# A selective scan inside a software pipeline of steps: its preparation in own buffers and in the experts' PSUM bank, batches spread over more steps, sums by four, softplus as one function

## The diff under test

The preparation (input product, convolution, step size, B and C rows, z gate) moves from banks 6 and 7 to bank 4, between two experts, and from `work` to the tiles `x_slots`, `h_s` and `step`. Room for them comes from `x_a` and `x_res` becoming one tile, `h_a` and `h_f` one, `y_b` and `y_f` one, and `th` single. The batches stand 27/8 steps apart instead of 21/8; fetches go on from one pair to the next; the order takes four channels' groups in turn; the sums take four batches at once. Softplus is one ScalarE function instead of Abs, Exp, Ln and five VectorE operations. The convolution's bias and factor 0.5 are folded into its weights. Nearly all of AT changes; its core for the scan:

```diff
-        SCAN, TURNED_S = 382, 3
+        SCAN = 388
-        FIRST, LAST = -96, STEPS * (PAIRS - 1) + 528
+        FIRST, LAST = -102, STEPS * (PAIRS - 1) + 538
-            s_turned_tensor=341, s_in_x_tensor=[342, 347], s_step_tensor=[356, 357], s_rows_tensor=358,
-            s_in_z_tensor=[361, 368], f_out_tensor=481,
-            s_store_sync=[368, 371], s_fetch_first_sync=371, s_fetch_sync=-5, s_sum_tensor=7
-            s_read_gpsimd=3, s_input_gpsimd=-4
+            s_turned_tensor=340, s_in_x_tensor=[348, 356], s_step_tensor=[364, 365], s_rows_tensor=374,
+            s_in_z_tensor=[390, 397], f_out_tensor=508,
+            s_store_sync=[372, 374], s_fetch_sync=-14, s_sum_tensor=6
+            s_read_gpsimd=4, s_input_gpsimd=-3
...
-        BATCH_AT = [21 * m // 8 for m in range(BATCHES)]
+        BATCH_AT = [27 * m // 8 for m in range(BATCHES)]
...
         def m_gate_tensor(pe, p, e):
+            if n >= GAP["turned"] and (n - GAP["turned"]) % NE == 0:
+                pe.wait_ge(n_h, (n - GAP["turned"]) // NE + 1)
+            for h in range(NH):
+                if n >= GAP["x"][h] and (n - GAP["x"][h]) % NE == 0:
+                    pe.wait_ge(s_cv, KC * (2 * ((n - GAP["x"][h]) // NE) + h + 1))
+            if n >= GAP["step"] and (n - GAP["step"]) % NE == 0:
+                pe.wait_ge(s_dt, NH * ((n - GAP["step"]) // NE + 1))
...
         def s_in_x_tensor(pe, p, h):
             pe.wait_ge(n_h, p + 1)
+            pe.wait_ge(m_b, experts_by(GAP["x"][h], p))
             if h:
                 pe.wait_ge(s_cv, KC * (2 * p + 1))
-            elif p:
-                pe.wait_ge(s_h, BATCHES * p)
-            nc.tensor.matmul(bank[6][:, :], win_t[:, h * P:(h + 1) * P], h_s, start=True, stop=True).then_inc(s_xz, 1)
+            nc.tensor.matmul(bank[4][:, :], win_t[:, h * P:(h + 1) * P], h_s[:, :], start=True, stop=True).then_inc(s_xz, 1)
...
+        def s_step_tensor(pe, p, h):
+            pe.wait_ge(s_xc, NH * (p + 1))
+            pe.wait_ge(m_b, experts_by(GAP["step"], p))
+            if h:
+                pe.wait_ge(s_dt, 2 * p + 1)
+            for k in range(NH):
+                last = nc.tensor.matmul(bank[4][:, :], w_dtx[:, k, h * P:(h + 1) * P], x_conv(p, k), start=(k == 0),
+                                        stop=(k == NH - 1))
+            last.then_inc(s_dtp, 1)
+
+        def s_step_scalar(act, p, h):
+            act.wait_ge(s_dtp, 2 * p + h + 1)
+            if h:
+                act.wait_ge(s_xc, NH * (p + 1))
+            nc.scalar.activation(dt_s[h], bank[4][:, :], ACT.Softplus, bias=b_dt[:, h:h + 1]).then_inc(s_dt, 1)
...
         def batch(m):
 
-            n = 2 * (m // 4) + m % 2
-            return n, ORDER[n], m // 2 % 2
+            n = 4 * (m // 8) + m % 4
+            return n, ORDER[n], m // 4 % 2
...
         def s_fetch_sync(sp, p, n):
+            sp.wait_ge(dt_out[n // 8], (n // 8 + 1) * 16 * (p + 1))
+            at = FETCHES * p + n - RING
+            if at >= 0:
+                done = BATCHES * (at // FETCHES) + last_batch_of(at % FETCHES) + 1
+                sp.wait_ge(s_dbx, done)
+                sp.wait_ge(s_da, done)
...
         def s_input_gpsimd(pool, p, m):
             if at >= HB:
-                pool.wait_ge(s_y, (at - HB) // 2 + 1)
+                pool.wait_ge(s_y, (at - HB) // 4 + 1)
...
         def s_sum_tensor(pe, p, m):
-            for k in (m - 1, m):
+            for k in range(m - 3, m + 1):
```

More of the change, by code:

```diff
@@ L47 @@
 HB = 6
+XSLOTS = 3
 RING = 4
@@ L158, in build @@
         ring = [cut((HB + 2 * k) * TOK, 2 * TOK).rearrange("p (r t) -> p r t", r=2) for k in range(RING)]
[L160 to L170, removed]
+        conv_s, conv_t = step[:, 0, :], step[:, 2, :]
+        dt_s = [step[:, 0, :], step[:, 2, :]]
+        dt_x = [step[:, 1, :], step[:, 0, :]]
+        gz_t = [step[:, 2, :], step[:, 1, :]]
         gate = sb("gate", [P, TILES, NE])
@@ L365, in build @@
+            f_root_gpsimd=517, s_step_vector=[364, 368],
         )
@@ L385, in expert_due, with before, gap, experts_by @@
             return (p, rest // EVERY) if rest % EVERY == 0 and 0 <= p < PAIRS else None
-        BATCH_AT = [21 * m // 8 for m in range(BATCHES)]
+        def before(at, st):
+            return max(0, min(PAIRS, (st - 1 - at) // STEPS + 1))
+        def gap(at):
+            return -((EXPERT + AT["m_gate_tensor"] - 1 - at) // EVERY)
+        GAP = dict(back=gap(AT["m_back_tensor"]), turned=gap(AT["s_turned_tensor"]), x=[gap(at) for at in AT["s_in_x_tensor"]],
+                   step=gap(AT["s_step_tensor"][1]), rows=gap(AT["s_rows_tensor"]), out=gap(AT["f_out_tensor"]),
+                   z=[gap(at) for at in AT["s_in_z_tensor"]])
+        def experts_by(k, p):
+            return min(NE * p + k, NE * PAIRS)
+        BATCH_AT = [27 * m // 8 for m in range(BATCHES)]
         def batch_due(lag, st):
@@ L482, in a_turned_scalar @@
                 act.wait_ge(a_q, p)
-            ln_out_scalar(act, LN_A, p, SA, CA, bank[3], h_a)
+            ended = before(AT["f_mix_tensor"], STEPS * p + AT["a_turned_scalar"])
+            if ended:
+                act.wait_ge(f_m, ended)
+            ln_out_scalar(act, LN_A, p, SA, CA, bank[3], h_x)
         def a_keys_tensor(pe, p):
             pe.wait_ge(a_h, p + 1)
-            nc.tensor.matmul(bank[3][96:128, :], wk_t[:, :], h_a[:, :], start=True, stop=True).then_inc(a_k, 1)
+            nc.tensor.matmul(bank[3][96:128, :], wk_t[:, :], h_x[:, :], start=True, stop=True).then_inc(a_k, 1)
         def a_keys_scalar(act, p):
@@ L498, in a_values_in_tensor @@
             for t in range(TILES):
-                last = nc.tensor.matmul(bank[3][:, t * KROWS:(t + 1) * KROWS], tile(h_a, t), wv_t[:, :], start=True, stop=True)
+                last = nc.tensor.matmul(bank[3][:, t * KROWS:(t + 1) * KROWS], tile(h_x, t), wv_t[:, :], start=True, stop=True)
             last.then_inc(a_v, 1)
@@ L511, in a_query_tensor @@
             for t in range(TILES):
-                last = nc.tensor.matmul(tile(bank[3], t), tile(h_a, t), wq_t[:, :], start=True, stop=True)
+                last = nc.tensor.matmul(tile(bank[3], t), tile(h_x, t), wq_t[:, :], start=True, stop=True)
             last.then_inc(a_q, 1)
@@ L616, in a_values_tensor @@
                 pe.wait_ge(a_y, 2 * p + 1)
-            if g == 3 and p >= 3:
-                pe.wait_ge(f_t, p - 2)
+            if g == 3:
+                ended = before(AT["f_back_tensor"], GROUP_STEPS * n + AT["a_values_tensor"])
+                if ended:
+                    pe.wait_ge(f_x3, ended)
             for kh in range(2):
@@ L660, in a_out_tensor @@
             pe.wait_ge(a_on, GROUPS * p + 2 * (b + 1))
-            if b and p >= 3:
-                pe.wait_ge(f_x, p - 2)
+            if b:
+                ended = before(AT["f_mix_tensor"], STEPS * p + AT["a_out_tensor"][b])
+                if ended:
+                    pe.wait_ge(f_t, ended)
             for g in range(G):
@@ L673, in a_back_tensor @@
             pe.wait_ge(a_y, 2 * p + 2)
+            ended = before(AT["f_end_tensor"], STEPS * p + AT["a_back_tensor"])
+            if ended:
+                pe.wait_ge(f_x, ended)
             back_tensor(y_a, bank[3], a_back)
@@ L680, in a_end_vector @@
                 dve.wait_ge(b_x, p - 1)
-            nc.vector.tensor_tensor(x1[:, p % 2, :, :], x_res[:, :, :], tokens(bank[3]), ALU.add).then_inc(a_res, 1)
+            nc.vector.tensor_tensor(x1[:, p % 2, :, :], x_in[:, :, :], tokens(bank[3]), ALU.add).then_inc(a_res, 1)
         def b_stats_vector(dve, p):
@@ L830, in m_gate_tensor @@
                 pe.wait_ge(b_h, p + 1)
[L831 to L834, removed]
+            if n >= GAP["back"] and (n - GAP["back"]) % NE == 0:
+                pe.wait_ge(b_x, (n - GAP["back"]) // NE + 1)
+            if n >= GAP["turned"] and (n - GAP["turned"]) % NE == 0:
[5 more added lines that the diff above has]
+                pe.wait_ge(s_dt, NH * ((n - GAP["step"]) // NE + 1))
+            if n >= GAP["rows"] and (n - GAP["rows"]) % NE == 0:
+                pe.wait_ge(s_bcc, (n - GAP["rows"]) // NE + 1)
+            if n >= GAP["out"] and (n - GAP["out"]) % NE == 0:
+                pe.wait_ge(f_y, (n - GAP["out"]) // NE + 1)
+            for h in range(NH):
+                if n >= GAP["z"][h] and (n - GAP["z"][h]) % NE == 0:
+                    pe.wait_ge(s_zg, 2 * ((n - GAP["z"][h]) // NE) + h + 1)
             if n:
@@ L842, in m_tanh_scalar @@
             act.wait_ge(m_g, n + 1)
-            if n >= 2:
-                act.wait_ge(m_a, n - 1)
-            nc.scalar.activation(th[:, n % 2, :], bank[4][:, :], ACT.Tanh, scale=0.5).then_inc(m_t, 1)
+            if n:
+                act.wait_ge(m_a, n)
+            nc.scalar.activation(th[:, :], bank[4][:, :], ACT.Tanh, scale=0.5).then_inc(m_t, 1)
         def m_silu_vector(dve, p, e):
@@ L877, in m_end_scalar @@
             act.wait_ge(m_w2, NE * (p + 1))
-            gate_scalar(bank[5], y_b, p, GB, b_y)
```

(125 more changed lines are left out.)

226 lines of the change are left out of this document (90 added, 136 removed).

## What the kernel has to compute

```python
xz = einsum('btd,ed->bte', x, W_in); x_inner, z = xz[..., :256], xz[..., 256:]
x_conv = silu(causal_conv4(x_inner, conv_w) + conv_b)
x_dbl = einsum('btd,ed->bte', x_conv, W_x)        # dt_low, B_ssm, C_ssm
dt = softplus(einsum('btr,dr->btd', dt_low, W_dt) + b_dt)
dA = exp(dt[..., None] * A)                       # A = -exp(A_log)
dBx = dt[..., None] * B_ssm[:, :, None, :] * x_conv[..., None]
h[t] = dA[t] * h[t - 1] + dBx[t]
y = einsum('btdn,btn->btd', h, C_ssm) * silu(z) + D_param * x_conv
out = einsum('btd,ed->bte', y, W_out)
```

## Where the time went without the edit

| | |
|---|---|
| median of 3 runs | 3093.99 us (3087.07 to 3099.05) |
| the profiled execution, its span | 3086.57 us, 3084.7 us |
| TensorE matmuls busy | 2578.7 us (84%) |
| VectorE busy | 2075.3 us (67%) |
| GpSimd busy | 1821.4 us (59%) |
| ScalarE busy | 1674.7 us (54%) |
| the chain that ended last | PE 34%, GpSimd 26%, issue 14%, VectorE 13%, ScalarE 6%, DMA 5% |

### Its profile

One profiled execution on the slowest core, in us unless ns is written; L12 is line 12 of the kernel. 1 busy time (PEld: TensorE's weight loads), 2 busy tenths in 40 slices (PEclk: granted clock), 3 DMA queues, 4 the chain that ended last, 5 costly groups with the idle time before them and its releaser, 6 DMA issues.

```text
span 3084.7 us, 36834 instructions
## 1 busy us (share of the span) xinstructions
PE 2578.7 (84%) x9792; PEld 1228.7 (40%) x9792; DVE 2075.3 (67%) x3274; ACT 1674.7 (54%) x4184; POOL 1821.4 (59%) x2311
## 2 busy tenths in 40 slices
PE   3789989889898988989898988989898988877643
PEld 2555444434343444434344444434344443322110
DVE  2345577676868677686867677686867768675644
ACT  1655655656565665656555665656565665533232
POOL 2012276583847577583847667484747657484946
PEclk9999999999999999999999999999999998988765
DMA  5333364554645464564646465564646455343332
GB/s 123 41 52 62 73 133 79 123 97 113 111 98 111 79 142 77 114 115 105 112 89 123 83 128 93 117 113 100 109 84 138 80 120 93 97 102 89 94 93 51
DMA packets 493115, 304.93 MB, mean 99 GB/s; under 512 B 347001, under 2 KB 413481, under 8 KB 492457
## 3 DMA queue, kind: packets, MB, share of 16 engines
q1 hardware_dynamic: 492908, 302.58, 48.5%
HBM read 242.21 MB, written 26.74 MB: 87 GB/s over the span
## 4 chain that ended last, share of the span: by engine, by line
PE 34%; POOL 26%; issue 14%; DVE 13%; ACT 6%; DMA 5%; SPq 2%; POOLq 0%; DVEq 0%; ACTq 0%
POOL work L1099 9%; POOL work L1110 9%; PE bank L566 6%; PE bank L856 4%; POOL zh L869 3%; PE bank L593 3%; PE bank L838 3%; DMA work<-dt_rows 3%; PE bank L621 2%; DVE work L1105 2%; PE bank L1122 2%; PE bank L874 2%; PE bank L970 2%; DVE nmax L573 2%; DMA dt_rows<-work 1%
## 5 line engine op out<-in xcount | busy, mean ns | idle before, releaser
L1105 DVE TENSOR_TENSOR_SCAN work<-bank,work 128x512 f32<-128x512 f32 x512 | 623.5, 1218 | 318.2 <-ACT bank L1087 183.8
L1110 POOL TENSOR_TENSOR work<-work,bc 128x512 f32<-128x512 f32 x512 | 658.2, 1287 | 139.1 <-DVE work L1105 138.1
L1099 POOL TENSOR_TENSOR work<-work,bc 128x512 f32<-128x512 f32 x512 | 652.1, 1274 | 123.2 <-DMA work<-dt_rows 99.7
L869 POOL TENSOR_TENSOR zh<-zh,w_bc 128x512 f32<-128x512 f32 x256 | 332.5, 1299 | 612.3 <-DVE zh L862 611.2
L583 ACT ACTIVATE probs<-bank,nmax 128x256 f32<-128x256 f32 x1024 | 474.3, 469 | 397.1 <-DVE nmax L573 396.6
L1087 ACT ACTIVATE bank<-work,neg_a 128x510 f32<-128x510 f32 x512 | 352.0, 688 | 463.4 <-DVE work L1105 454.1
L566 PE MATMUL bank<-ke,q_all 96*128 96x256 f32 x2048 | 557.4, 396 | 14.6 <-DMA q_all<-q_rows 14.6
L566 PEld LDWEIGHTS bank<-ke,q_all 96*128 96x128 f32 x2048 | 380.9, 197 | 227.8 <-issue 175.9
L573 DVE TENSOR_REDUCE nmax<-bank 128x2 f32<-128x512 f32 x512 | 348.5, 681 | 156.5 <-PE bank L566 143.6
L1122 PE MATMUL bank<-work,sel_d 128*32 128x512 f32 x1024 | 305.5, 678 | 110.4 <-POOL work L1110 110.4
L856 PE MATMUL bank<-h_b,w_t 128*128 128x512 f32 x512 | 301.7, 673 | 109.9 <-DVE zh L852 105.3
(11 more groups left out here) (203 smaller groups left out, 2763.4 us busy)
## 6 DMA issues: line engine op xcount, KB each, us to landing
work<-dt_rows SPq DMA_DIRECT2D x256, 512.0 KB
w_bc<-w_rows_d SPq DMA_DIRECT2D x256, 256.0 KB, 8.8
ke<-ke SPq DMA_DIRECT2D x128, 256.0 KB, 9.4
bc<-bc_rows SPq DMA_DIRECT2D x64, 256.0 KB
dt_rows<-work SPq DMA_DIRECT2D x32, 512.0 KB, 5.0
q_all<-q_rows SPq DMA_DIRECT2D x512, 8.0 KB
x_a<-in_x SPq DMA_DIRECT2D x16, 256.0 KB, 9.3
q_rows<-xn_a SPq DMA_DIRECT2D x16, 256.0 KB, 2.7
```

Source lines behind the costliest of these rows:

```text
L869: nc.gpsimd.tensor_tensor(zh[:, n % 3, :], zh[:, n % 3, :], w_bc[:, n % WB, :], ALU.mult).then_inc(m_p, 1)
L1099: nc.gpsimd.tensor_tensor(hb[at % HB], ring[n % RING][:, 1, :], bc[:, s, :], ALU.mult).then_inc(s_dbx, 1)
L1105: nc.vector.tensor_tensor_scan(hb[at % HB], bank[6][:, :], hb[at % HB], 0.0, ALU.mult, ALU.add).then_inc(s_h, 1)
L1110: nc.gpsimd.tensor_tensor(hb[at % HB], hb[at % HB], bc[:, SG + batch(m)[2], :], ALU.mult).then_inc(s_hc, 1)
```

## On the chip

New time over old: 0.9558, so faster.

| | median | ratio to before, 95% interval |
|---|---|---|
| before | 3092.9 us (3087.07 to 3099.05) | |
| after | 2956.78 us (2949.57 to 2962.1) | 0.9558 [0.953, 0.9586] |

A forecast was written before the change was run, and what follows sets the result against it. GpSimd's uneven scan work held the pair; after the change TensorE's 155 us would remain, 159 us a pair. 3094 - 208 (steady periods) - 44 (end) + 23 (steps, sums) = 2865 us, between 2770 and 2975.

The forecast's parts named there:

- the way to the other side: Shared bank: each handover stops TensorE for a round trip; eight stops of 3 us more give about 3140 us; slower 0.08.
- GpSimd holds the period: Steady pair of 175.33 us: scan products fill GpSimd in 88 of 128 steps and leave it nearly idle in the rest.
- VectorE loses some 8 us a pair: Steady pair: VectorE, busy 129.29 us before, loses some 8 us of work.
- TensorE's 155 us of work remain, most of its 20 us of idle time goes: 159 us a pair: Steady pair: TensorE's work remains, most idle time goes; 159 us a pair, 208 us less over 13 intervals.
- The routing stretch stays VectorE's: Routing stretch: VectorE, busy 27.93 of 32.00 us, still sets it, so some TensorE idle time stays.
- The two last pauses shrink from 47 and 41 to 22 us each: End without attention: GpSimd's two gaps without scan work shrink to about 22 us each, some 44 us less in all.
- Against it 15 us for more steps and 8 for the sums by four: Costs: 16 more program steps, about 15 us; six buffers make products wait in the last scans, 8 us.

## Review

### Why the prediction was right in its direction and too large in its size

**The main cause.** The kernel got faster because the scan's products, which are GpSimd's, no longer stand in 84 of a pair's 128 steps but in 108. GpSimd's empty pause between two scans fell from 52.8 to 19.6 us a pair and the pair's period from 175.4 to 165.1 us; 13 such periods are 133 us, and the medians differ by 136. The edit that shows it: a version of the changed kernel with the old order of batches and sums by two took 2925.85 us, and with the spacing and the steps tied to it put back, 3181.14 us. Own buffers and the experts' bank are what allows the spacing (in the old buffers the preparation waits for the scan before it), but they bring nothing alone: with the old spacing that kernel is 2.9% slower than the one before. The forecast had that price of the moved preparation only as the way to the other side. The 255 us overstate the spacing's worth against the kernel before, since the table of steps was laid out for the wider one and part of them only pays this price back. The kernel before with only the lighter softplus and convolution took 3063.04 us, so spacing and buffers together brought 137 us from there and the lighter work 29; the changed kernel's new order of batches and sums by four gave 31 back.

**Point by point.**
- *GpSimd holds the period, for it is full in one part and empty in the other.* Right, as above.
- *VectorE loses some 8 us a pair.* It lost 11 (128.5 to 117.2). With that alone in the kernel before the period fell by 1.8 us. A busy sum and a period that fall by the same amount proved nothing.
- *TensorE's 155 us of work remain, most of its 20 us of idle time goes: 159 us a pair.* This is the term that was most wrong. The period was 165.1 us, 6.1 more, 79 us over 13 periods. TensorE's idle time, which was to fall from 20 to 4 us a pair, was 18.0 us on average after the change and 19.4 before. The busy part, taken as fixed, fell instead, from 156.0 to 147.1 us a pair at the same granted clock of 0.96, and the sums by four account for that (305.5 us in the run before, 166.9 after, 8.7 a pair). With sums by two it was 151.6 us with 13.7 idle, at a granted clock of 0.99 and the same time of the kernel. So the forecast's split was wrong on both sides and its total came nearer than its parts. What filled the idle time was in part the fetches, which had no term: the new order by four channels' groups refills a ring slot within four batches (13.5 steps, 17.4 us), where the old one had six (15.75 steps), and the changed kernel's chain shows fetches of up to 19.17 us. With a quarter of each fetch's bytes the period was 160.7 us and the time 2890.01 us. That is close to the 159 by luck: it is made of 145.1 us busy and 15.6 idle.
- *The routing stretch stays VectorE's.* Right in kind: VectorE was busy 20.30 of 23.00 us there after the change, 27.93 of 32.00 before.
- *The two last pauses shrink from 47 and 41 to 22 us each.* They shrank further, to 17.7 and 16.4 us. The 47 was misread: it starts at a sum of TensorE, 3.6 us ahead of the end of GpSimd's last product, and the pause was 43.5 us.
- *Against it 15 us for more steps and 8 for the sums by four.* Wrong in kind and size. The last three scans took 141.4, 112.9 and 100.7 us instead of 114.3, 99.3 and 83.2, 58 us more, which ate the 51 us won in the pauses. With nothing but sums by two the last scan still took 100.7 us. The versions divide the 58 us. With own buffers and the moved preparation, but the old spacing, the old order and sums by two, the three took 127.7, 102.2 and 86.5 us, 20 us more than before. The wide spacing added 24 us (140.2, 111.1 and 89.3 us), where attention has no more work to put between the batches. The new order with its short room for a fetch, with sums by four, added the other 14, of which 11 in the last scan.
- *The way to the other side: each handover of the shared bank stops TensorE for a round trip.* It does so only briefly. Over the whole run TensorE stood 22.5 us for the convolution to leave the bank (16 times, 3.3 at most), 14.3 us for the z gate, 7.8 us for the softplus and 8.2 us for the experts to leave it to the z product, 3.3 us a pair in all; in the kernel before the convolution and the z gate alone, in banks 6 and 7, cost it 52.7 us. The least of it is where I had expected the most, at the two step products with the softplus and its table load. TensorE of the changed kernel in order of time:

```profile
1529.26 1.96 PE L1007 MATMUL bank<-x_slots,w_dtx 128*128 128x512 f32 x4
1531.05 0.60 PE L607 MATMUL bank<-ident,probs 128*128 128x128 f32 x4
1532.08 1.96 PE L1007 MATMUL bank<-x_slots,w_dtx 128*128 128x512 f32 x4 [0.43 <-ACT step L1015]
1533.87 1.03 PE L580 MATMUL bank<-ke,q_all 96*128 96x256 f32 x4
...
1537.73 0.63 PE L607 MATMUL bank<-ident,probs 128*128 128x128 f32 x4 [0.60 <-ACT probs_t L615]
```

TensorE stood 0.43 us for the first softplus and 0.60 us behind the table load, since other products stand between. ScalarE pays more. In order of time:

```profile
1527.88 1.28 ACT L1015 ACT_TABLE_LOAD   x1
1531.25 0.69 ACT L1015 ACTIVATE step<-bank,b_dt 128x512 f32<-128x512 f32 x1 [2.09 <-PE bank L1007]
1534.07 0.69 ACT L1015 ACTIVATE step<-bank,b_dt 128x512 f32<-128x512 f32 x1 [2.14 <-PE bank L1007]
1534.78 1.28 ACT L597 ACT_TABLE_LOAD   x1
```

Two loads and 4.2 us of waiting once a pair, on an engine that is busy for 101 of 164 us. Softplus as one function saved no load: 16 of 1283 ns ahead of it in the whole run and 14 ahead of the softmax's exponential, as many as before (16 and 14). The Trainium skill (ScalarE activation tables: per-element evaluation and per-set limits, What a function is on this engine) says that two functions in different sets are one such load of 1283 ns apart; the trace agrees with that number.

The two profiled runs differ by 124.4 us where 229 were forecast. Of the 105 us between, 75 lie in the steady periods, 29 at the end (7.8 us more instead of 21 less) and 1 ahead of the first scan.

What stays open: what holds the 18 us of TensorE's idle time a pair beyond the fetches, the 36 us between the version with the old order and the one with a quarter of the bytes, and why the moved preparation with the old spacing is 118 us slower than the old preparation with the same lighter softplus and convolution; no run takes the last apart.

### What to carry to other kernels

Where engines run one program of steps, look for the engine that is full in one part of the period and empty in the other. Spreading its work paid more here than making VectorE's sum smaller, and the private buffers paid because they allowed that spread, not by themselves. When the order of work changes, count again for each ring how many batches lie between a slot's release and its next use, and compare this with the longest fetch in the trace, not with a typical one. Don't forecast a period as one engine's busy time plus a little: here the busy time fell by 59 us in 13 periods with the sums by four, the idle time rose by 56, and the kernel took the same time.

### What the runs showed of the hardware

- Sums into different 32 partitions of a bank ran side by side. A batch's sum is two records and writes 32 of bank 7's 128 partitions, and those issued together write different ones. A group of four batches (8 records, first line, the changed kernel) took as long as a group of two (4 records, second line, sums by two):

```profile
1414.51 1.07 PE L1154 MATMUL bank<-work,sel_d 128*32 128x512 f32 x8
...
1407.74 1.05 PE L1154 MATMUL bank<-work,sel_d 128*32 128x512 f32 x4
```

 The next product started 1.00 us after the start of the first and 0.98 us after that of the second. Over the run the 512 sums (1024 records) were busy for 166.9 us by four and 304.8 us by two. The kernel was no faster for it.
- The granted clock of whole runs was 0.928 to 0.935 in the changed kernel and 0.945 to 0.952 with sums by two, in all four runs of each, at the same time within the intervals. TensorE had more idle time in the first.
- A 512 KB fetch by broadcast took 8.56 to 19.17 us in the changed kernel's chain, while the DMA engines were busy for 0.59 of a period at 114 GB/s. The Trainium skill (DMA: Bandwidth & Descriptors, Specifications) gives 435 GB/s as the fabric's ceiling; an estimate by that figure is 1.2 us, a lower bound. No fetch in these chains comes near it, and the ring has to be laid out for the longest, not for 9 us.
- TensorE's clock fell after short waits. In the changed kernel's chain the same pair of expert products reads

```profile
1409.69 1.07 PE bank L871 x2
...
1427.96 2.01 PE bank L871 x2
```

 2.01 against 1.07 us is the half clock, 1.2 against 2.4 GHz. Ahead of the second TensorE had stood 0.85 us for VectorE (up to 1421.53) and 1.97 us for ScalarE's norm (up to 1425.93), which waited for GpSimd's root. The granted clock is the third number from the end in the busy times of 1418 to 1424, 1424 to 1427.4 and 1427.4 to 1432 us:

```profile
1418.00:1424.00 6.00, 5.11 (x20) 2.76 (x19) 4.75 (x13) 2.71 (x7) 4.68 (x18) 1.00 0.71 143
1424.00:1427.40 3.40, 1.47 (x9) 1.12 (x9) 2.01 (x3) 3.26 (x10) 3.40 (x4) 0.98 0.84 180
1427.40:1432.00 4.60, 4.60 (x14) 1.93 (x17) 2.28 (x5) 3.76 (x10) 2.82 (x3) 0.64 0.70 177
```
